# The opening of a gated cross-attention and expert layer in another order, its bias added by GpSimd three rounds later

**Profile.** How to read it: one execution, slowest core, us unless ns; L and a number is a source line. 1 busy time by engine, 2 the same in 40 slices (tenths; PEclk the granted TensorE clock), 3 DMA queues, 4 the chain that set the end, 5 groups by cost and what they waited for, 6 DMA issues and landing times.

```text
span 401.3 us, 13831 instructions
## 1 busy us (share of the span) xinstructions
PE 315.7 (79%) x4010; PEld 255.9 (64%) x4011; DVE 274.2 (68%) x1088; ACT 223.6 (56%) x660; POOL 222.2 (55%) x368
## 2 busy tenths in 40 slices
PE   0488999999999999977405999999999989998200
PEld 0246666666666666655304899999999989997100
DVE  4758999999999999975762455554555545554287
ACT  1358887777777778853011555555555555554140
POOL 4322457777777777667730455555455545454262
PEclk9999999999999999999555999999999999999855
DMA  6943432212222200100132121222122222120296
GB/s 161 296 145 108 125 119 74 78 61 73 84 80 82 82 30 30 35 30 31 45 86 47 48 59 55 64 60 65 57 62 63 62 60 56 56 59 27 84 356 189
DMA packets 40332, 33.91 MB, mean 85 GB/s; under 512 B 5046, under 2 KB 33112, under 8 KB 40288
## 3 DMA queue, kind: packets, MB, share of 16 engines
q1 hardware_dynamic: 35360, 24.65, 21.3%
q0 software_dynamic: 4352, 8.43, 6.0%
q10 hardware_dynamic: 576, 0.26, 0.3%
HBM read 18.02 MB, written 15.83 MB: 84 GB/s over the span
## 4 chain that ended last, share of the span: by engine, by line
PE 35%; POOL 19%; DMA 13%; issue 13%; DVE 8%; ACT 2%; SPq 1%; POOLq 0%; DVEq 0%; ACTq 0%
PE main_scores L667 12%; PE main_scores L681 11%; POOL expert_rows L426 11%; DMA choice_rows<-y_s,dest 9%; PE main_scores L600 3%; POOL rstd L453 3%; PE mixed L641 2%; DVE x_all L878 2%; DVE x_all L882 2%; DMA yc<-choice_rows 1%; POOL rstd L446 1%; POOL values L442 1%; POOL x_all L433 1%; PE max_scores L658 1%; PE mixed L615 1%
## 5 line engine op out<-in xcount | busy, mean ns | idle before, releaser
L466 POOL DMA_INDIRECT choice_rows<-y_s,dest x72 | 80.0, 1112 | 90.6 <-DVE y_s L859 79.0
L531 ACT ACTIVATE hT<-main_scores,ex_cur 128x128 f32<-128x128 f32 x288 | 82.3, 369 | 79.5 <-PE main_scores L667 70.9
L667 PE MATMUL main_scores<-xtT,ex_cur 128*128 128x128 f32 x576 | 81.7, 286 | 4.2 <-DVE xtT L854 3.1
L737 DVE TENSOR_REDUCE negmax<-max_scores 128x8 bf16<-128x1024 f32 x64 | 77.6, 1213 | 8.0 <-PE max_scores L568 7.9
L681 PE MATMUL main_scores<-w_sb,hT 128*128 x576 | 81.1, 284 | 0.4 <-ACT hT L531 0.4
L667 PEld LDWEIGHTS main_scores<-xtT,ex_cur 128*128 128x128 f32 x576 | 71.4, 195 | 10.2 <-DVE xtT L854 8.7
L426 POOL DMA_INDIRECT expert_rows<-xrow,slot_i x64 | 64.2, 1003 | 16.8 <-issue 16.1
L681 PEld LDWEIGHTS main_scores<-w_sb,hT 128*128 128x128 f32 x576 | 70.6, 193 | 1.8 <-issue 0.6
L849 DVE COPY ex_cur<-ex_sb 128x644 f32 x72 | 35.8, 498 | 51.2 <-issue 33.5
L513 ACT ACTIVATE probs<-main_scores 128x1024 f32<-128x1024 f32 x64 | 62.0, 1021 | 8.4 <-issue 5.0
L600 PE MATMUL main_scores<-qT,kT 32*128 32x512 f32 x256 | 38.4, 667 | 4.3 <-ACT mT L489 3.9
(11 more groups left out here) (132 smaller groups left out, 488.8 us busy)
## 6 DMA issues: line engine op xcount, KB each, us to landing
xt<-expert_rows SPq DMA_DIRECT2D x72, 64.5 KB, 1.8
choice_rows<-zeros SPq DMA_DIRECT2D x16, 256.0 KB, 2.2
yc<-choice_rows SPq DMA_DIRECT2D x16, 256.0 KB, 5.8
ex_sb<-in_L_ffn_W_dram SPq DMA_DIRECT2D x4, 512.0 KB, 5.1
w_sb<-in_L_ffn_W_dram SPq DMA_DIRECT2D x4, 512.0 KB, 4.4
out_dram<-x_all SPq DMA_DIRECT2D x8, 256.0 KB, 3.0
x_all<-in_x_dram SPq DMA_DIRECT2D x5, 384.0 KB, 6.4
ctx_all<-in_ctx_dram SPq DMA_DIRECT2D x5, 384.0 KB, 6.6
```

The source lines that it names most:

```text
L466: nc.gpsimd.indirect_dma_start(y_dram, bass.IndirectOffsetOnAxis(ap=dest[:, v, :], axis=0), y_s[:, v, :], None, bounds_check=last_row, oob ...
L531: last = nc.scalar.activation(hT[:, v % 2, c, :], H_BANK[v % 2][:, c * P:c * P + P], ACT.Gelu, bias=ex_cur[:, v, FF + D + c:FF + D + c + 1])
L667: last = nc.tensor.matmul(H_BANK[v % 2][:, c * P:c * P + P], ex_cur[:, v, c * P:c * P + P], xtT[:, v % 2, :], start=True, stop=True)
L737: V.tensor_reduce(negmax[:, m % 3, 2 * h:2 * h + 2, 0:J], S_ALL[:, :].rearrange("p (g j k) -> p g j k", g=2, j=J), AX.X, ALU.max, negate=T ...
```

**Starting point.**

- median of three executions: 402.06 us (400.1 to 402.23)
- the profiled execution: 403.13 us
- its span in the trace: 401.3 us
- busy in the span: PE, DVE: 315.7 us, 274.2 us
- ACT, POOL: 223.6 us, 222.2 us
- mean granted clock of TensorE: 0.933
- opening: DVE begins the first LayerNorm: 8.00 us after the start
- rounds end, expert stage begins: at about 205 and 215 us

**Task.**

```python
# _layernorm(x): (x - mean) / sqrt(var + 1e-5)
energy = jnp.einsum('nqhd,nkhd->nhqk', q, k)          # q from _layernorm(x), k and v from ctx
attn = jax.nn.softmax(energy / sqrt(128), axis=3)
out = jnp.einsum('nhql,nlhd->nqhd', attn, v).reshape(N, q_len, 128)
x = x + tanh(g_xattn) * (out @ w_out.T + b_out)
# then: _layernorm(x), logits with Wg, the two best experts of each token, a position in each,
# gelu(xe @ W1 + b1) @ W2 + b2 for the tokens of each expert, and
x = x + tanh(g_ffn) * (y_first * w1 + y_second * w2)
```

**Patch.** Four edits, all in the order of work.

1. SP loads the second chunk of x and ctx (sequences 2 to 7) ahead of the gates and small weights, no longer behind them.
2. POOL writes only what DVE needs first (`col_i`, `diff_i`, `row_i`, `lane_i`, `neg_half`, `negmax`), signals `iota_done` behind `neg_half`, and writes the other constants at the end of its round 0 (`constants`).
3. The preparation of the weights goes into the rounds: DVE copies `wout_p` at the start of round 0 (`order_weights`), PE transposes at the start of round 1 (`prepare`, now into two `main_scores` banks), DVE scales at the start of round 2 (`scale_weights`, with `earlier`, and with a wait for `pool_const`), where PE also waits for `prep_done`.
4. POOL adds the bias at stage b and no longer at stage x, that is to sequence t - 3 in round t.

```diff
+        PREP_AT = 0
...
             load_sequences(0)
+            load_sequences(1)
             sp.dma_start(gates[:, 0:1], g_xattn.partition_broadcast(P)).then_inc(gate_loaded, 16)
...
-            for k in range(1, len(CHUNKS) - 1):
+            for k in range(2, len(CHUNKS) - 1):
                 load_sequences(k)
...
+            nc.gpsimd.memset(neg_half[:, :], -0.5).then_inc(iota_done, 1)
             nc.gpsimd.memset(negmax[:, :, :, :], 0.0).then_inc(negmax_clear, 1)
...
+            def constants():
+                for j in range(2):
+                    nc.gpsimd.memset(values[:, :, :, j, :, 16 * (1 - j):16 * (2 - j)], 0.0)
+                    nc.gpsimd.memset(values[:, :, :, j, :, 16 * j + HD:16 * j + 16], 1.0)
...
+                nc.gpsimd.memset(zeros[:, :], 0.0).then_inc(pool_const, 1)
...
-                if x is not None:
-                    if x == 0:
+                if b is not None:
+                    if b == 0:
                         pool.wait_ge(prep_done, 3)
-                    pool.wait_ge(xn_ready, at(x, 1, 1))
-                    nc.gpsimd.tensor_tensor(x_all[:, cols(x)], x_all[:, cols(x)], bias_out[:, :], ALU.add).then_inc(xb_done, 1)
+                    pool.wait_ge(xn_ready, at(b, 1, 1))
+                    nc.gpsimd.tensor_tensor(x_all[:, cols(b)], x_all[:, cols(b)], bias_out[:, :], ALU.add).then_inc(xb_done, 1)
...
+                if t == PREP_AT:
+                    constants()
...
+            def prepare():
+                pe.wait_ge(w_loaded, 64)
+                pe.wait_ge(wout_ordered, 1)
+                nc.tensor.transpose(E_BANK[0][:, 0:P], wout_p[:, :], ident[:, :]).then_inc(woutT_psum, 1)
+                nc.tensor.transpose(E_BANK[1][:, 0:E * NF], b1_rows[:, :], ident[0:E * NF, 0:E * NF]).then_inc(b1T_psum, 1)
...
+                if t == PREP_AT + 1:
+                    prepare()
+                if t == PREP_AT + 2:
+                    pe.wait_ge(prep_done, 3)
...
+            def order_weights():
+                dve.wait_ge(w_loaded, 64)
+                V.tensor_copy(wout_p[:, :].rearrange("p (s g k) -> p s g k", s=2, g=G),
+                              wout_sb[:, :].rearrange("p (g s k) -> p s g k", s=2, g=G)).then_inc(wout_ordered, 1)
+            def scale_weights():
+                dve.wait_ge(pool_const, 1)
+                V.tensor_scalar(earlier[:, :, :], pair_i[:, :, :], 0.0, None, ALU.is_lt)
+                dve.wait_ge(tanh_done, 1)
+                dve.wait_ge(woutT_psum, 1)
...
+                if t == PREP_AT:
+                    order_weights()
+                if t == PREP_AT + 2:
+                    scale_weights()
```

45 lines of the change are left out of this document (14 added, 31 removed).

**Effect.** New time over old: 0.9936, so faster.

The kernel before took 401.75 us in the median of six runs (400.1 to 402.23), the changed one 398.19 (397.4 to 399.35, six runs). The ratio is 0.9936, with a 95% interval of 0.9914 to 0.9957: 2.6 us less, or 1.7 to 3.5. The two medians are 3.6 us apart, a little outside that interval. The forecast was 399.9. The profiled execution took 399.35 us, its span 397.5, at a granted clock of 0.929.

A forecast was written before the change was run, and what follows sets the result against it. DVE was taken to set the pace in the attention rounds (48.7 of 50 us). In the opening 3.3 us gained less 1.1 behind POOL's memsets gave 2.2 off the median of 402.06: 399.9 us, range 397.8 to 402.1.

The forecast's parts named there:

- What bounds it: Attention rounds: DVE sets the pace, busy 48.7 of 50 us; the change moves only the opening, handed on whole.
- Constants: Opening: DVE starts by 2.0 and is free at 3.4 at the latest, since POOL signals after the few constants needed.
- The loads: Opening, SP's queue: ctx lands at 6.7, weights at 7.6 after 0.9 us of traffic; xn 1 at 7.85, gain 3.3 us.
- The rival of the late weights: Opening: weights land at 12.3, deciding from 9.8 on; the end 2.5 us later, 404.6 us; chance 0.07.
- tanh: Opening, ACT: gates at 7.0 to 7.3, kT 0 at about 7.4 against 10.69, also a gain of 3.3 us.
- POOL's constants and xn 2: Opening: POOL writes until 12.05 and holds DVE's xn 2 to its last memset; gain falls to 2.1 to 2.2 us.
- The rival without a wait: Opening: xn 2 is not held by POOL, so the gain stays 3.3 us, 398.8 us; chance 0.10.
- The rival of one instruction's wait: Opening: xn 2 waits for one POOL instruction at most (0.51 us), gain 2.8 us, 399.3 us; chance 0.20.
- Weights on PE and DVE: Rounds 1 and 2: PE's waits hide the transposes; DVE's 0.57 and 0.1 us of scaling just fit 0.78 us idle.
- The bias: POOL: 0.46 us more in each of rounds 31 to 34, hidden by its waits for DVE; no gain in early rounds.
- Slow rounds: Opening, PE: one more round of slow scores costs 0.95 us, leaving a gain of 1.2, 400.9 us; chance 0.15.
- The sum: Whole kernel: 3.3 us gained by xn 1, 1.1 lost behind POOL's memsets, 2.2 us net, 399.9 us.

The follow-up runs named there:

- e3: The kernel before with only POOL's early signal and later constants (`pair_i` kept early): 401.54 us, ratio 1.0007.
- e1: The changed kernel with the old order of loads, gates and small weights ahead of the second chunk: 396.74 us, ratio 0.9895 to the kernel before.
- e12: The changed kernel with x of the second chunk ahead of gates and weights but its ctx behind them: 396.31 us, ratio 0.9888 to the kernel before.
- e4: The kernel before with only the second chunk loaded ahead of gates and weights: 402.88 us, ratio 1.0059.
- e5: The changed kernel with ACT's tanh moved to the end of its round 0: 398.56 us, ratio 0.9923 to the kernel before.
- e8: The kernel before with 13 tests ahead of it, each running DVE instructions beside POOL work or none; its whole time says nothing.
- e10: The changed kernel with ACT's table loaded early, tanh at round 0's end, `wout_p` copy and transposes in mid round 1: 397.66 us, 0.9926 to the kernel before.
- e11: The changed kernel again, word for word, in a later series: 397.56 us, ratio 0.9935 to the kernel before.
- e2: The kernel before with only POOL's bias add moved three rounds later: 400.99 us, ratio 1.0007.
- e9: The kernel before with twelve tests ahead, nearer the real opening: signal from an iota, more DVE instructions or later starts; its whole time says nothing.

**Why the prediction came out as it did.**

*What bounds it.* Right. The steady rounds are as before, and what reaches round 1 is handed on whole: 2.84 us at round 2, 2.85 at round 11.

*Constants.* Right: DVE free at 3.0 (forecast 3.4 at the latest), the first LayerNorm at 3.01. One small thing was misread: of what DVE needs, `neg_half` had not run by 1.97 before but at 2.79; it takes 0.1 us. e3 shows that alone it is worth nothing.

*The loads.* The direction was right, the size wrong. The weights came at 8.69 and not 7.6. ctx landed at 6.5 for 6.7, so the mis-sized term is the 0.9 us for the traffic of the gates and weights behind ctx: it measured 2.2. The trace shows the engines idle for 0.61 of the time from 6 to 7 us while each small load takes 3.2 to 4.4 us from issue to landing, against 2.4 to 3.4 in e1, where no chunk of 384 KB stands ahead. The last of them is issued at 5.28, so the time from issue to landing, not the amount of traffic, was the thing to add: 5.28 + 2.4 = 7.7 even undelayed, and 1.0 more as measured. In e12, with x alone ahead, the last takes 2.4 again (issued at 4.69), so the 1.0 comes with ctx ahead or with what is then queued behind; which of them isn't shown. e1 and e4 give the price of the edit, 1.3 in the set and 2.0 alone. Part by part I asked only whether the changed order still gained, and not what the same set would give without it, though the wait of 1.06 us for the weights was there to be read. A bound for that was at hand: the old loads with DVE free give the weights at 6.6, xn 1 at 6.85 and 4.3 us. The rival of the late weights didn't occur: they landed 3.4 us behind their issue and not 7.2, but only 1.1 us short of the 9.8 from which it would have decided.

*tanh.* It came at 7.76 for 7.1, kT 0 at 7.87 for 7.4. That the two waits end nearly together was right, and so was that removing one alone doesn't help (e5, 0.27 us). But a step was missing. Before, the path through DVE had 0.64 us to spare at the first maximum. So xn 1 could be late by that much more than kT 0 at no cost, and the gain was that of kT 0 (2.8), not of xn 1 (2.3).

*POOL's constants and xn 2.* This step failed. The forecast took 1.1 us off for a hold to the last memset; in the changed kernel xn 2 took 0.34 at 11.09, with POOL's second memset of 128 columns just started (11.08) and its iotas next (11.24). Under iotas alone nothing was held in e8, which would fit, but e10's xn 2 also came within an iota and was held; the cause isn't shown. The nearest row, DVE's first instruction of before, was read rightly and is no rule. Other executions gave 0.1 more (e1, e5, e11), 0.33 more (e3) and 1.15 more (e10), so both ends of the range occur, and which one comes was not to be known. The rival without a wait had the right mechanism here (gain stays, 398.8) and got 0.10, though its reason, xn's form, was refuted by e8. With the measured xn 1 its sum would have been 2.3, and 2.8 with DVE's slack: 399.3. The rival of one instruction's wait has that very number, 2.8, by luck: there was no such wait, and the weights came later than it assumed.

*Weights on PE and DVE.* Right. PE transposes at 9.84 and 10.25 under DVE's maximum, and DVE scales from 13.15 on, with 0.15 us left ahead of the next maximum. But the wait for `pool_const`, reckoned at 12.05 with DVE there at 13.9, was up at 13.04 with DVE there at 13.15: 0.1 us to spare and not 1.85.

*The bias.* Right: e2, and the rows of rounds 32 and 33, where POOL's wait shrank by 0.4 us and stayed above nought.

*Slow rounds.* In the changed kernel two rounds with 2.09 us, as before; so the rise came behind the same work. But e11 has one. As a rival it was sized at 0.95 us by the row, and measured 1.4 over the round. It is rather a spread between executions than an effect of the change. The Trainium skill (TensorE: Matmul & The Clock Gate, What's actually happening) says too that the number of slow matmuls at the start changes from run to run, and the trace agrees.

*The sum.* 3.3 − 1.1 = 2.2 was forecast; it was 2.84 in the opening, and 2.6 by the ratio. The late weights took 1.0 of the 3.3 from xn 1, DVE's slack gave 0.55 of that back, and no hold left 1.1 in place. These errors partly cancel, and the number looks better than the argument; that is luck.

**What to carry to other kernels.**

When a step is freed from a wait, write down for every path that meets behind it when it ends and how much it has to spare; the end is the latest of them, and a gain on one path that has slack is not the gain. Price each edit of a set also against the set without it: a reordering of loads can lose within a change that gains, and moving just the part that is needed first (x, not ctx) cost nothing here, though it can't be told from moving nothing (e1). Before the first activation of ACT is moved, look where its table load goes with it.

**What the hardware showed.**

- A DVE instruction beside POOL's memsets: held for 0.93 us under one of 0.95 (e8). Under five it took 0.43 to 0.45 in most tests, where it was let go 0.07 to 0.08 us behind the second, and 0.29 or 0.30 in three, behind the first (e8, e9). It took 1.32 under the same five in the real opening, and 1.49 over memsets and iotas in e10. Statistics were not held (0.29), nor was a two-pointer form under iotas alone (0.35).
- POOL's memset was in turn stretched, from 0.31 to 0.39 us, when DVE got in ahead of it (e8).
- Loads of 0.5 and 4 KB behind two of 384 KB took 4.4 and 3.4 us to land, against 3.4 and 2.4 without them. The DMA engines were busy for 0.39 of the microsecond from 6 to 7, and for 0.94 of the next.
- The granted clock reads 1.00 throughout the opening, in stretches in which the same scores take 2.09 us and later 1.14, a ratio of 1.8, near that of the levels 1.2 and 2.4 GHz. When they become fast differed by a round between two executions of one kernel, worth up to 1.4 us.
- ACT's table load took 1.28 us and followed the first activation: at 0.70 where that one stood at the top, at 5.71 on the path where it stood behind a wait.
